# Turning the normalised activations on two 64-row tiles

## The diff under test

A call of `xln_transpose` now turns a whole half `h`, both chunks, into both of its banks. Each 128-pixel square is turned by two instructions: one takes the pixels in partitions 0 to 63 and writes 128x64 elements to the first bank, the other takes partitions 64 to 127 and writes 128x64 to the second. The round `r` now stands for a half and the lower or upper 64 pixels of each block, instead of for a chunk and a half. `xln_out` and `xln_low` therefore read a whole bank as before and write (or read) plane_h and plane_l in pieces of 64 elements. Two calls replace four for each image, and both banks are opened ahead of the first transpose of a call.

```diff
--- before.py
+++ after.py
@@ -19,6 +19,7 @@
 HB = BLK // 2
 HEADS, DH = 8, 32
 HPC = P // DH
+HROW = P // 2
 GROUP = 8
 TAPS, CENTRE = 9, 4
 OUTER = [tap for tap in range(TAPS) if tap != CENTRE]
@@ -318,6 +319,15 @@
             c, h = ROUNDS[r]
             return t[:, h * HB:(h + 1) * HB, c * P:(c + 1) * P]
 
+        def squares(bank):
+            return bank[:].rearrange("p (c b s) -> p c b s", c=CC, s=HROW)
+
+        def pixel_rows(plane, r):
+
+            h, i = r // 2, r % 2
+            blocks = plane[:, :, h * HALF:(h + 1) * HALF].rearrange("p c (b s) -> p c b s", s=P)
+            return blocks[:, :, :, i * HROW:(i + 1) * HROW]
+
         def interior(padded, h):
             return padded[:, 1 + h * H // 2:1 + (h + 1) * H // 2, 1:1 + W]
 
@@ -734,10 +744,9 @@
                 last.then_inc(emptied[b], 1)
 
             def xln_low(n, r):
-                c, h = ROUNDS[r]
                 bank, b, _ = slot(n, "xln", r)
                 dve.wait_ge(done[n]["xln_hi_ready"], nth("xln_out", n, r))
-                nc.vector.tensor_tensor(half(plane_l[n], c, h), bank[:], half(plane_h[n], c, h).bitcast(F32),
+                nc.vector.tensor_tensor(pixel_rows(plane_l[n], r), squares(bank), pixel_rows(plane_h[n], r).bitcast(F32),
                                         ALU.subtract).then_inc(emptied[b], 1)
 
 
@@ -1164,10 +1173,9 @@
                 last.then_inc(emptied[b], 1)
 
             def xln_out(n, r):
-                c, h = ROUNDS[r]
                 bank, b, turn = slot(n, "xln", r)
                 act.wait_ge(filled[b], turn + 1)
-                copy(half(plane_h[n], c, h), bank[:]).then_inc(done[n]["xln_hi_ready"], 1)
+                copy(pixel_rows(plane_h[n], r), squares(bank)).then_inc(done[n]["xln_hi_ready"], 1)
 
             def conv_out(n, name, h):
 
@@ -1602,14 +1610,19 @@
                     last = mm(bank[:], aT[n][:, k, c * P:(c + 1) * P], half(xs[n], k, h), start=k == 0, stop=k == CC - 1)
                 last.then_inc(filled[b], 1)
 
-            def xln_transpose(n, r):
-                c, h = ROUNDS[r]
-                bank, b = opened(n, "xln", r)
+            def xln_transpose(n, h):
+
+                tiles = [(opened(n, "xln", 2 * h + i), slice(i * HROW, (i + 1) * HROW)) for i in range(2)]
                 for r_in in (2 * h, 2 * h + 1):
                     wait_emptied(pe, n, "gT1", r_in)
-                for k in range(HB):
-                    last = transpose(bank[:, k * P:(k + 1) * P], gT[n][:, h * HB + k, c * P:(c + 1) * P])
-                last.then_inc(filled[b], 1)
+                for c in range(CC):
+                    for k in range(HB):
+                        at = (c * HB + k) * HROW
+                        for (bank, b), rows in tiles:
+                            last = nc.tensor.transpose(bank[:, at:at + HROW], gT[n][rows, h * HB + k, c * P:(c + 1) * P],
+                                                       ident[rows, rows])
+                            if c == CC - 1 and k == HB - 1:
+                                last.then_inc(filled[b], 1)
 
             def conv(n, name, h):
                 col = COLUMN[name] * P
@@ -1773,11 +1786,9 @@
             attend(1, 0)
             gn_mean1(1)
             attend(1, 3)
-            xln_transpose(0, 3)
-            xln_transpose(0, 2)
+            xln_transpose(0, 1)
             attend(1, 2)
             attend(1, 1)
-            xln_transpose(0, 1)
             xln_transpose(0, 0)
             gn_var1(1)
             conv(0, "k0", 1)
@@ -1799,10 +1810,8 @@
             q_transpose(0, 2)
             depthwise(0, "v1", 1, 0)
             depthwise(0, "v1", 1, 1)
-            xln_transpose(1, 3)
-            xln_transpose(1, 2)
+            xln_transpose(1, 1)
             xln_transpose(1, 0)
-            xln_transpose(1, 1)
             q_transpose(0, 0)
             depthwise(0, "v1", 1, 2)
             depthwise(0, "v1", 0, 0)
```

## What the kernel has to compute

```python
x = x + _L0_conv_ref(_gn(x), ...)      # x: (16, 256, 32, 32), float32
x = x + _L1_conv_ref(_gn(x), ...)

def _L1_conv_ref(fmap, g_norm, wq1, wq_dw, wk1, wk_dw, wv1, wv_dw, w_out, g_out):
    x = chan_ln(fmap, g_norm)              # over the 256 channels of each pixel
    q = dwconv3(conv1x1(x, wq1), wq_dw)    # 1x1 convolution, then 3x3 by channel
    k = dwconv3(conv1x1(x, wk1), wk_dw)
    v = dwconv3(conv1x1(x, wv1), wv_dw)
    ...
    q = jax.nn.softmax(q, axis=-1) * SCALE
    k = jax.nn.softmax(k, axis=-2)
    context = jnp.einsum('bnd,bne->bde', k, v)
    out = jnp.einsum('bnd,bde->bne', q, context)
    ...
    return chan_ln(conv1x1(jax.nn.silu(out), w_out), g_out)
```

## Where the time went without the edit

| | before |
|---|---|
| median of 3 runs | 187.62 us (186.96 to 200.33) |
| profiled execution's own time | 187.24 us |
| its span, slowest core (all cores) | 185.4 us (182.2 to 185.4) |
| TensorE matmul (PE) busy | 165.6 us, 89% |
| weight load (PEld) busy | 126.1 us, 68% |
| VectorE (DVE) busy | 147.5 us, 80% |
| ScalarE (ACT) busy | 126.6 us, 68% |
| GpSimd (POOL) busy | 56.6 us, 31% |
| mean granted TensorE clock of that core | 0.985 |

### Profiler output for the unedited kernel

How to read it: one execution, slowest core, us unless ns; L and a number is a source line. 1 busy time by engine, 2 the same in 40 slices (tenths; PEclk the granted TensorE clock), 3 DMA queues, 4 the chain that set the end, 5 groups by cost and what they waited for, 6 DMA issues and landing times. The chain is left out here.

```text
span 185.4 us, 3688 instructions; the slowest of 8 cores (182.2 to 185.4 us)
## 1 busy us (share of the span) xinstructions
PE 165.6 (89%) x1298; PEld 126.1 (68%) x1298; DVE 147.5 (80%) x286; ACT 126.6 (68%) x234; POOL 56.6 (31%) x79
## 2 busy tenths in 40 slices
PE   0399999999989999998999999999997799989960
PEld 0378897746765588876868877777885369666750
DVE  0569749641896599999999999999999899995390
ACT  3000460024605979999989999999999989993960
POOL 8994001000322013554223233133323111062220
PEclk9999999999999999999999999999999799999997
DMA  6995000000000000589999999999899995300155
GB/s 191 232 304 186 0 0 5 4 0 0 4 0 5 0 2 4 113 163 177 184 186 197 178 180 189 191 173 196 153 204 187 172 185 98 63 0 4 57 213 186
DMA packets 6354, 21.25 MB, mean 115 GB/s; under 512 B 832, under 2 KB 832, under 8 KB 6208
## 3 DMA queue, kind: packets, MB, share of 16 engines
q0 software_dynamic: 4032, 14.68, 42.0%
q1 hardware_dynamic: 2304, 6.33, 10.8%
HBM read 4.23 MB, written 2.10 MB: 34 GB/s over the span
## 5 line engine op out<-in xcount | busy, mean ns | idle before, releaser
L756 DVE SCALAR_TENSOR_TENSOR plane_q<-pad_q,params,plane_q 128x1024 f32<-128x1024 f32 x25 | 31.5, 1276 | 0.0
L387 POOL TENSOR_TENSOR ln_rstd<-ln_var,minus_half 128x2 f32<-128x2 f32 x16 | 14.8, 932 | 30.9 <-DVE ln_var L701 16.0
L1623 PE MATMUL bank<-plane_h_f32r,convT_hi 128*128 128x512 f32 x48 | 19.7, 410 | 0.2 <-DVE plane_l_f32r L740 0.2
L412 POOL DMA_DIRECT2D plane_g<-tap_product x13 | 11.4, 879 | 25.4 <-DMA plane_g<-tap_product 14.1
L756 DVE SCALAR_TENSOR_TENSOR plane_g<-pad_k,params,plane_g 128x1024 f32<-128x1024 f32 x15 | 19.0, 1279 | 0.1
L1623 PE MATMUL bank<-plane_h_f32r,convT_lo 128*128 128x512 f32 x48 | 19.0, 395 | 0.0
L1623 PE MATMUL bank<-plane_l_f32r,convT_hi 128*128 128x512 f32 x48 | 19.0, 395 | 0.0
L1709 PE MATMUL bank<-woutT,plane_t 128*128 128x256 f32 x64 | 15.3, 383 | 0.7 <-ACT plane_t L1256 0.7
L1117 ACT ACTIVATE plane_g<-bank,gn_columns 128x512 f32<-128x512 f32 x8 | 5.5, 686 | 14.8 <-DVE gn_columns L641 13.5
L1207 ACT ACTIVATE tap_product<-pad_k,params 128x1024 f32<-128x1024 f32 x13 | 15.2, 1168 | 0.3
L1602 PE MATMUL bank<-x,wmid 128*128 128x512 f32 x32 | 15.2, 609 | 0.0
(11 more groups left out here) (165 smaller groups left out, 421.4 us busy)
## 6 DMA issues: line engine op xcount, KB each, us to landing
plane_g<-tap_product POOLq DMA_DIRECT2D x13, 512.0 KB, 4.9
plane_t<-tap_product POOLq DMA_DIRECT2D x8, 512.0 KB, 5.3
plane_q<-tap_product POOLq DMA_DIRECT2D x7, 512.0 KB, 5.0
x<-in_x SPq DMA_DIRECT2D x4, 512.0 KB, 8.5
result<-x SPq DMA_DIRECT2D x8, 256.0 KB, 2.7
wmid<-in_w_mid SPq DMA_DIRECT2D x1, 1028.0 KB, 9.4
conv_raw<-in_w_conv SPq DMA_DIRECT2D x1, 768.0 KB, 13.2
woutT<-in_w_outT SPq DMA_DIRECT2D x1, 256.0 KB, 13.3
```

Of the source, the lines that this page charges most:

```text
L387: nc.gpsimd.tensor_tensor(ln[i][n]["rstd"][:, blocks], ln[i][n]["var"][:, blocks], minus_half[:, blocks], ALU.pow).then_inc(done[n][f"ln_r ...
L412: nc.gpsimd.dma_start(out=dw[n][name], in_=tap_product[n][TAP_BUFFER[n][name, k]][:], accum_op=ALU.add).then_inc(done[n]["added_" + name], 16)
L756: nc.vector.scalar_tensor_tensor(acc, seen, taps[:, COLUMN[name], tap:tap + 1], acc, ALU.mult, ALU.add).then_inc(done[n]["tap_" + name], 1)
L1623: last = mm(bank[:], w[:, k, col:col + P], half(v, k, h), start=i == 0, stop=i == len(parts) - 1)
```

## On the chip

New time over old: 1.0082, so slower.

The changed kernel takes 188.76 us (median of 6 runs, 187.89 to 189.48) against 187.41 us for the kernel before beside it (median of 6, 186.96 to 200.90). The ratio is 1.0082, with a 95% interval of 1.0042 to 1.0121: slower, by about 1.5 us. In a later set of runs the same kernel came to a ratio of 1.0056 (1.0029 to 1.0083). In some executions one die of the chip runs at a lower clock whatever the kernel; ratios leave these out (without them the executions average 187.20 us before and 188.72 after), and where a trace holds such a die only cores of the other are read.

A forecast was written before the change was run, and what follows sets the result against it. TensorE's transposes were to shrink, with waits for ScalarE and VectorE limiting the gain: image 0 at most 0.5 us, image 1 about nothing. Likeliest 0.3 us off 187.6 gave 187.3 us, 186.2 to 189.0 in 8 of 10 cases.

The forecast's parts named there:

- 32 more instructions: TensorE's transposes in both images: 32 instructions become 64, while the columns streamed in total stay the same.
- the sum: Whole kernel: 0.2 to 0.5 us saved of 187.6, likeliest 0.3, from image 0, with about nothing from image 1.
- The pitch of a pair: TensorE's transposes: two 64-row tiles side by side may take 0.07 to 0.10 us, or about 0.13 if one after another.
- the saving of a group: TensorE: a group of eight transposes saves 0.2 to 0.5 us if the row tiles run side by side.
- the whole transpose: TensorE before the change, image 0: groups of eight transposes take 1.04 us each, about 0.13 us apiece.
- What of it reaches the end: Image 0 gives at most one group's saving, 0.5 us, as TensorE waits for ScalarE; VectorE swallows image 1's.
- The evictions in pieces of 64: ScalarE and VectorE reading and writing strided halves: still 512 elements each, taken as unchanged.
- The strongest way to slower: TensorE's half-height transposes keep 0.13 us without overlap: 4.2 us added there, about 190.4 us; slower by over 2% has 0.04.

## Afterwards

### Why the prediction was right or wrong

**The outcome.** The forecast was 187.3 us, 0.3 us faster than before, within 186.2 to 189.0. The measured 188.76 us lies in that range, but on the other side of before: the ratio is 1.0082 (1.0042 to 1.0121). The step that failed first: the forecast counted 32 more instructions than before and gave them no cost but their time in the array. The main cause was not in the sum: TensorE runs out of instructions. The change adds 64 instructions (32 matmuls and 32 weight loads) to its stream of 2797, which is loaded 256 at a time. One load ends behind the 2235th. In the kernel before that place lies in the output products, which TensorE reaches 93 to 96 us after the first channel normalisation on ScalarE. In the changed one it lies in the second of two products that make the context of k and v, at 86 us. There TensorE stops on all eight cores behind the 51st of 64 small matmuls, for 1.57 to 4.31 us, median 2.67. The output products start 2.2 us later (95.07 against 92.83), and the end comes 1.5 us later (128.82 against 127.35).

**How it is shown.** The unchanged kernel with 65 idle instructions ahead of its work stopped in the same product one matmul earlier, which is again behind the 2235th instruction, for 1.06 to 2.98 us. The changed kernel was measured beside two copies with idle instructions ahead, in the time in which TensorE waits for x. As it is it took 1.0056 of before (1.0029 to 1.0083). With 193 more instructions it took 1.0015 (0.9994 to 1.0036), and with 129 more 0.9992 (0.997 to 1.0015), both without the standstill. More instructions made it faster, since they moved the place. In all 24 records of a core with the stop, TensorE goes on 2.2 to 2.9 us after an instruction packet starts.

**Why that place is bad and others are not.** The packet of instructions that ends the wait starts 85.8 to 88.4 us after the first normalisation, and before had it at 85.4 to 86.6, so it is about as early in both. In the unchanged kernel TensorE spends that time in a wait for VectorE (about 1.3 us) and then in eight attention matmuls (5.4 us), and needs the new instructions only at 93. In the changed one it needs them at about 86, as 115 small context matmuls and their weight loads make up nearly the whole load ahead: its 256 instructions are done in 3.5 to 4.0 us, where every other load of this kernel lasts at least 8. The packet starts 3.0 to 5.7 us after that load begins, and TensorE goes on 2.3 to 2.5 us after that. A load's end inside the burst is harmless otherwise: the unchanged kernel has one behind the 23rd matmul of the first context product, and the changed one with 129 more instructions behind the 54th, both after loads of over 10 us, and neither stops. The DMA engines are full with transfers of tap products then (a DMA share of 0.98 from 140 to 148 us of the slowest core's span), and the standstill is longest on the core whose packet starts last (88.4 us, 4.31 us of standstill). That these transfers hold the packet up fits this but was not tried by itself. The Trainium skill's "Advanced Engine Details and Errata", section "ISA Cache", states "Cache line size: 16KB → 256 instructions" and "Only 2 cache lines!". The trace agrees on the size: packets of 16384 bytes, 11 of them for streams of 2797 and 2861 instructions and 12 for one of 3054. No run here counts the lines.

**What followed from the standstill.** It replaced a wait of about 1.3 us for VectorE, so the attention products began only 1.6 us later (89.18 against 87.60). The rest of the 2.2 us came from them. They take 4.04 us at the full granted clock and 5.40 us where the clock stands at its lower level, 1.2 instead of 2.4 GHz, for 3.4 us. Before, five cores had such a stretch of 3.4 us, two none and one 6.9 us. In the changed kernel five cores had 6.8 us of it, two 3.4 us and one none, and on the slowest core the products took 6.36 us. On six of these seven the clock fell during the standstill or within 0.3 us of its end. At the end 0.8 us of the delay was made up.

**The pitch of a pair was right, the saving of a group was not.** The prediction said that two 64-row transposes side by side take 0.07 to 0.10 us, and that a group of eight such pairs saves 0.2 to 0.5 us. Pairs came every 0.062 us, so even a little faster than said. It had the whole transpose wrong, though: 1.04 us for a row of eight was read as 0.13 us each, but that length holds the latency of the last one, and their starts are 0.109 us apart. That alone would still leave a saving of 0.37 us. The group saved 0.04 us. The term that was left out is the change between the 128-row tile and the 64-row ones, 0.33 us for each visit: 0.09 us on entering, 0.05 behind the first pair, 0.09 behind the last one and 0.10 behind the first 128-row matmul. By the Trainium skill's "TensorEngine Tiling (Array Packing)", section "Key Properties", changing the tiling mode drains TensorE; the trace agrees, with these losses at both ends of the group.

**What of it reaches the end.** The prediction said that image 0 gives at most one group's saving, since TensorE waits for ScalarE behind the second group, and image 1 nothing, since VectorE swallows it. Both held. The first convolution of image 0 starts 0.06 us earlier than before (7.36 against 7.42 us after the first normalisation), the first of image 1 0.05 us earlier, at 39.21 against 39.26. TensorE was 0.25 us ahead after image 1's transposes, and then waited longer for VectorE's low half (0.44 us against 0.24). The evictions in pieces of 64 cost nothing: ScalarE's two still take 1.10 us, and VectorE's are 0.68 us each as before. Of the forecast gain of 0.3 us the traces show 0.06 at these places. The times of the changed kernel without the standstill, 1.0015 and 0.9992 of before, can't tell that from nothing.

**The strongest way to slower was the wrong one.** It had every half-height transpose keep 0.13 us with no overlap, for 190.4 us. The pairs overlap. The kernel became slower by a way that the prediction did not hold: not by the time of the added instructions but by their number. That the time still fell inside the stated range was luck.

### What to carry to other kernels

Count instructions as well as time when TensorE's stream grows or shrinks: any edit moves the places at which its loads of 256 end. A load made up nearly whole of tiny matmuls, run through in under 4 us while the DMA engines were full, cost 2.7 us of standstill here, far from the edit. A gap put down to "issue" within a product that waits for no semaphore, at the same matmul on every core, is its mark; move the place with idle instructions in a wait before judging the edit. Two row tiles side by side brought the pitch of small transposes from 0.109 to 0.062 us, but each visit paid 0.33 us for the change of tile, so groups of eight between full-height work gained next to nothing.

### What the runs showed of the hardware that was not expected

- Places of loads are exact: TensorE stopped behind its 2235th instruction on all 24 cores seen, behind the 51st matmul with 64 more instructions (two runs of the changed kernel) and behind the 50th with 65 more (one run of the unchanged one).
- An instruction packet among the transfers goes with a later transfer. In the changed kernel one starts at 34.3 to 35.8 us instead of 42.1 to 45.5, and the sixth tap transfer, issued at the same time as before (32.35 against 32.40), landed at 38.43 instead of 37.20 us. With 193 idle instructions ahead no packet starts between 27 and 45 us, and it landed at 37.15. The delay was made up by the issue of the seventeenth transfer (63.68 against 63.74).
- The two matmuls of a row pair start 3 ns apart, and pairs follow each other after 62 ns with 64 moving columns each.
